# A graph layer on one core: eight register loads made one, and the order of four things at the start

### What does this kernel compute?

```python
h = jnp.maximum(_layernorm(x), 0.0)
edge_input = concatenate([h[src], h[dst], edge_features, coordination[src], coordination[dst]])
messages = silu(edge_input @ mW1 + mb1) @ mW2 + mb2
aggregated = segment_sum(messages, dst, num_segments=n_nodes)
u = silu(concatenate([h, aggregated, coordination]) @ uW1 + ub1)
x = x + layernorm(h + u @ uW2 + ub2) * gamma + beta
```

### Which lines change?

SyncE's eight loads of one register each become one load instruction of eight registers. On GpSimd the gathers of step 0 come ahead of the three loads of gamma, beta and the counting row. On ScalarE, in the iteration where edge step 0's messages are evicted, the normalising of step 1's ends comes ahead of that eviction. On TensorE the idle products of iterations 1 to 3 go from 4, 3, 3 to 5, 2, 4, and one more stands in each of them behind the turning of the ends.

```diff
@@ SyncE, find_windows
-                    return [sp.value_load(first_edge[0:1, bass.ds(N_TILES * soon.n + j, 1)]) for j in range(N_TILES)]
+                    regs = [sp.alloc_register(f"first{next(names)}") for j in range(N_TILES)]
+                    sp.load(regs, first_edge[0:1, bass.ds(N_TILES * soon.n, N_TILES)])
+                    return [sp.snap(r, donate=True, min_val=0, max_val=EDGES_PAD) for r in regs]
@@ GpSimd
-            for dst, source in (
-                    (gamma_row[:, 0, :], gamma.rearrange("(o n) -> o n", o=1).broadcast_to([P, H])),
-                    (beta_row[:, 0, :], beta.rearrange("(o n) -> o n", o=1).broadcast_to([P, H]))):
-                pool.dma_start(dst, source).then_inc(late_loaded, 16)
-            pool.dma_start(iota[:, :, :].rearrange("p j m -> p (j m)"), iota_row.rearrange("(o n) -> o n", o=1).broadcast_to([P, N_STEP])).then_inc(iota_loaded, 16)
-            run_steps(pool, body, scatter)
+            def load_rows():
+                for dst, source in (
+                        (gamma_row[:, 0, :], gamma.rearrange("(o n) -> o n", o=1).broadcast_to([P, H])),
+                        (beta_row[:, 0, :], beta.rearrange("(o n) -> o n", o=1).broadcast_to([P, H]))):
+                    pool.dma_start(dst, source).then_inc(late_loaded, 16)
+                pool.dma_start(iota[:, :, :].rearrange("p j m -> p (j m)"), iota_row.rearrange("(o n) -> o n", o=1).broadcast_to([P, N_STEP])).then_inc(iota_loaded, 16)
+
+            run_steps(pool, body, scatter, load_rows)
@@ TensorE, body
-                    if it.mode != NODES_ONLY and isinstance(it.n, int) and BEFORE_FLAG <= it.n < NODE_LAG:
-                        keep_busy(4 if it.n == BEFORE_FLAG else 3)
+                    early = it.mode != NODES_ONLY and isinstance(it.n, int) and BEFORE_FLAG <= it.n < NODE_LAG
+                    if early:
+                        keep_busy((5, 2, 4)[it.n - BEFORE_FLAG])
                     turn_ends(it.nodes_upto(0))
+                    if early:
+                        keep_busy(1)
                     turn_nodes(it.edges_upto(-1))
@@ ScalarE, body
-                    evict_messages()
-                    norm_ends(range(2 * E_TILES))
+                    if e and isinstance(e.n, int) and e.n == 0:
+                        norm_ends(range(2 * E_TILES))
+                        evict_messages()
+                    else:
+                        evict_messages()
+                        norm_ends(range(2 * E_TILES))
```

More of the change, by code:

```diff
@@ L1 @@
 from contextlib import ExitStack
+from itertools import count
 import concourse.bass as bass
@@ L311, in _ @@
         def _(sp):
+            names = count()
             def load_edges(s):
```

### Where does the old version spend its time?

The page is one execution under the profiler, slowest core; times in us unless marked ns, Lnnn a source line. Parts: engine busy times, 40 slices in busy tenths (PEclk is TensorE's granted clock), DMA queues, the critical chain, the costliest instruction groups (busy, mean ns, idle before and its releaser), DMA issues.

```text
span 686.5 us, 17715 instructions
## 1 busy us (share of the span) xinstructions
PE 622.7 (91%) x3756; PEld 447.0 (65%) x3756; DVE 620.1 (90%) x2905; ACT 546.5 (80%) x1181; POOL 498.4 (73%) x447
## 2 busy tenths in 40 slices
PE   2879999999999999999999999999999999999872
PEld 1346776676676676776776776766766767767652
DVE  4666989999999999999999999999999999998787
ACT  1469998898898888888898898888888898898620
POOL 7777878887787887887777777788787888873100
PEclk9999999999999999999999999999999999999997
DMA  6545566676666666666676676666676676674332
GB/s 147 184 121 141 160 189 182 183 194 182 175 198 183 181 193 181 184 192 178 189 198 170 187 199 171 185 199 172 185 203 168 185 205 176 181 213 132 92 83 96
DMA packets 91988, 119.07 MB, mean 173 GB/s; under 512 B 20250, under 2 KB 65493, under 8 KB 91944
## 3 DMA queue, kind: packets, MB, share of 16 engines
q1 hardware_dynamic: 64436, 43.37, 22.7%
q0 software_dynamic: 12752, 26.57, 20.5%
q10 hardware_dynamic: 14756, 48.66, 18.4%
HBM read 79.63 MB, written 38.70 MB: 172 GB/s over the span
## 4 chain that ended last, share of the span: by engine, by line
DVE 33%; POOL 19%; issue 19%; PE 10%; DMA 10%; ACT 4%; SPq 3%; DVEq 1%; POOLq 0%; ACTq 0%
POOL ends_in L447 18%; DMA ends_in<-in_rows,end_idx 9%; DVE y_out L888 9%; DVE stats L921 6%; DVE stats L911 3%; DVE stats L973 3%; DVE centred L858 3%; DVE stats L972 2%; SPq L388 2%; ACT ends_norm L672 2%; SPq L379 1%; PE ps_hid L598 1%; ACT x_norm L672 1%; PE ps_t L569 1%; PE ps_upd L610 1%
## 5 line engine op out<-in xcount | busy, mean ns | idle before, releaser
L447 POOL DMA_INDIRECT ends_in<-in_rows,end_idx x392 | 384.2, 980 | 113.5 <-issue 105.1
L672 ACT ACTIVATE ends_norm<-ends_in,minus,rstd 128x128 f32<-128x128 f32 x392 | 160.4, 482 | 6.2 <-DVE minus L1025 5.1
L672 ACT ACTIVATE x_norm<-x_in,minus,rstd 128x128 f32<-128x128 f32 x392 | 155.5, 482 | 0.0
L598 PEld LDWEIGHTS ps_hid<-match,msg_in 113*128 113x128 f32 x784 | 99.3, 191 | 83.2 <-DVE match L874 57.2
L470 POOL TENSOR_TENSOR x_beta<-x_in,beta_row 128x1024 f32<-128x1024 f32 x47 | 111.2, 2366 | 36.0 <-DVE y_out L888 20.2
L888 DVE SCALAR_TENSOR_TENSOR y_out<-centred,rstd,x_beta 128x128 f32<-128x128 f32 x392 | 127.9, 335 | 2.7 <-issue 0.4
L598 PE MATMUL ps_hid<-match,msg_in 113*128 113x128 f32 x784 | 108.0, 280 | 21.0 <-DVE match L874 20.8
L766 ACT ACTIVATE hidden_n<-ps_hid,node_bias 128x512 f32<-128x512 f32 x98 | 67.2, 686 | 63.1 <-PE ps_hid L598 59.1
L921 DVE BATCH_NORM_STATS2 stats<-ps_upd 128x6 f32<-128x128 f32 x392 | 109.5, 288 | 3.5 <-issue 2.6
L610 PE MATMUL ps_upd<-w_out,hidden_n 128*128 128x128 f32 x784 | 105.2, 278 | 7.9 <-DVE centred L858 7.9
L858 DVE SCALAR_TENSOR_TENSOR centred<-ps_upd,y_mean,gamma_row 128x128 f32<-128x128 f32 x392 | 107.3, 338 | 0.0
(11 more groups left out here) (92 smaller groups left out, 782.0 us busy)
## 6 DMA issues: line engine op xcount, KB each, us to landing
out<-y_out ACTq DMA_DIRECT2D x48, 512.0 KB, 2.8
x_in<-in_x_steps ACTq DMA_DIRECT2D x44, 512.0 KB, 4.2
msg_in<-msgs SPq DMA_DIRECT2D x392, 56.4 KB
msgs<-msg SPq DMA_DIRECT2D x49, 258.0 KB, 2.7
ends_in<-in_rows,end_idx POOLq DMA_INDIRECT x392
feat_t<-in_attr SPq DMA_DIRECT2D x25, 128.0 KB
x_in<-in_x_steps SPq DMA_DIRECT2D x5, 512.0 KB, 3.6
feat_t<-coords SPq DMA_DIRECT2D x98, 2.0 KB
```

What stands on the lines that cost most here:

```text
L447: nc.gpsimd.indirect_dma_start(out=dst, out_offset=None, in_=rows, in_offset=bass.IndirectOffsetOnAxis(ap=end_idx[s.slot // 2][:, s.slot % ...
L598: last = nc.tensor.matmul(ps_hid[:, cols(j)], msg_in[k.half][0:WINDOW + 1, j, 0:H], match[k.half][0:WINDOW + 1, j, :], start=False, stop=j ...
L672: return nc.scalar.activation(dst, source, function, bias=minus[was][:, c:c + 1], scale=rstd[was][:, c:c + 1])
```

### How fast was the old version?

| what | value |
|---|---|
| median of three runs | 687.73 us (686.38 to 688.04) |
| the profiled execution, time | 688.41 us |
| the profiled execution, span from first to last instruction | 686.5 us |
| busy: PE, DVE, ACT, POOL | 91%, 90%, 80%, 73% of the span |
| mean granted TensorE clock | 0.985 |

### What was predicted before the run?

GpSimd and VectorE were taken to hold each other in a loop, window loads mattering only before 100 and after 590 us. Entry 1.6 + tail 3.2 = 4.8 us off 687.73 gave 682.9, range 680.6 to 686.4.

### What happened to the run time?

The kernel now needs 0.73% less time.

Ten runs of the changed kernel have their median at 681.91 us (679.6 to 684.61), ten of the kernel before at 687.41. The ratio is 0.9927 [0.9908, 0.9946]. The medians differ by 5.5 us and the ratio gives 5.0, where 4.8 was forecast. The profiled execution took 680.75, with a span of 678.9.

A forecast was written before the change was run, and what follows sets the result against it.

The forecast's parts named there:

- a load near 0.8: Sign of being wrong: SyncE's new eight-register load takes near 0.8 us, where about 1.4 was forecast.
- The middle is worth nothing: From 100 to 590 us nobody waits for window loads, so SyncE's earlier window issues were costed at nothing.
- The slower rival: Earlier window transfers hit each middle step's last gather landing, 0.2 us in each of 38 steps; 690.5 us, chance 0.07.
- s = 2.1: SyncE's saving per step: eight loads of 3.5 us replaced by one of 1.4; bounds 0.85 and 2.75.
- Tail 3.2: After 590 us: 1.1 from VectorE's window wait at 630.26 plus 2.1, SyncE's whole saving per step, at 643.04.
- The wait at 630: VectorE's 1.11 us wait for windows at 630.26 in the tail, forecast to vanish.
- Under 1.2 at 643: Sign of being right: VectorE's window wait at 643 in the tail, two waits totalling 3.1 us before, falls under 1.2.
- Entry 1.6: Gain entering the loop, at GpSimd's x_beta of 96.49: taken as 1.6 us, between 1.4 and 2.16.
- The lead of the first gather: GpSimd's first gather, ahead of the three row loads, starts at 2.94 instead of 3.75, 0.8 us earlier.
- the delay of the second step's gathers: Row loads now precede GpSimd's second-step gathers: start 15.55 instead of 14.54, 1.0 us later, bounds 0 and 1.8.
- only 0.3 of slack: ScalarE's x_norm at 51.55 was taken to follow VectorE's coefficients of 51.25, so late gathers start it 0.7 later.
- the swap passes nothing on: ScalarE's second norms ahead of the first eviction, up to 1.8 us earlier, were costed at nothing beyond 0.3 of slack.

The follow-up runs named there:

- head_only: The changed kernel with the eight single loads put back, all edits of the start kept; 686.67 us, ratio 1.0033.
- swap_and_load: The kernel before plus only the one eight-register load and step 1's norms ahead of the eviction; 679.95 us, ratio 0.9905.

### Why was the prediction right?

The time was met, 681.91 for 682.9, and the mechanism at the end of the kernel was the one forecast. Two signs that the prediction had named for being wrong came true all the same: a load near 0.8, and a first gather still at 3.7. And that the sum comes out is in part luck. Between the two profiles of the kernel before and the three of the changed one the tail gave 3.4 and the entry 0.3 of the 5.0; the other 1.3 lies in the middle, which was forecast at nothing and varies by more than that in one program. By steps:

- **The middle is worth nothing.** Right as far as can be told: 496.1 (mean of 495.96, 495.97 and 496.42 in three profiles) against 499.45 and 495.45, and 495.36 in head_only, which also has the eight loads. The slower rival, windows that collide with landing gathers in each step, is excluded: it needed 0.18 a step, 6.8 us, and VectorE's waits for gathers between 100 and 590 us did not grow (8.7 and 6.3 before, 6.3, 5.9 and 6.1 after).
- **s = 2.1.** Right by two errors. The load was mis-sized (0.79, not 1.4), which alone would give 2.7; and the windows' wait for the store just issued was missed, which gives about 0.6 a step of it back (24.1 us in 38). Store to first window: 4.55 to 2.44 at the entry, 2.1 less; 5.26 to 2.77 in the median of the middle, where the eight loads take longer. The prediction had asked what the loads covered only on VectorE's side, not on SyncE's own queue. The Trainium skill, "DMA: Bandwidth & Descriptors", section "Anatomy of one DMA", fits a transfer at 2.0 us and its bytes at 436 GB/s; for the 258 KB of this store that is an estimate of 2.6, and the trace's median from issue to landing is 2.5, though the fit is for transfers that GpSimd issues and SyncE issues this one.
- **Tail 3.2.** Right in sum: 1.67 + 1.73 = 3.4, and 77.83 to 74.44 by the stages. Its two terms were off against each other. The eviction ahead of the last waiting match came 1.74 earlier behind the one before it (13.68 to 11.94), where 1.1 was forecast, and that match 1.66 sooner behind the eviction (10.67 to 9.01), where s = 2.1 was. The wait at 630 vanished, as stated. "Under 1.2 at 643" was wrong: 2.27 is left at 637.13, because VectorE came earlier too, by nearly as much as the windows.
- **Entry 1.6.** The weakest step. The lead of the first gather, 0.8, did not exist (0.04 later); the delay of the second step's gathers was 1.62, not 1.0, near its bound of 1.8. That x_norm at 51.55 has "only 0.3 of slack" behind the coefficients of 51.25 was a wrong reading: in the changed kernel it starts at 51.70, 0.15 later and not 0.7, while the coefficients of 51.25 come at 54.01. So it doesn't use these, but those of the iteration before (41.62 in the kernel before). The delay went another way, through TensorE's idle time and granted clock, to a first node product 1.1 late. That the swap passes nothing on was right here for another reason: the late coefficients eat it. Where they are on time it passes on 1.5 us to the norms at the same clock (31.89 to 30.41, before and swap_and_load). In the first profile the entry is 0.7 ahead; over three profiles the fifth x_beta is at 109.44 against 109.78 (mean of 109.22 and 110.34), so about 0.3, inside the spread.
- **What carries it.** The load: alone 0.995 and 0.991 in its two timings, the whole change 0.9927, 0.9927 and 0.9933. The edits of the start cost without it (head_only) and together add nothing to the time that can be told with it: by the profiles, the moved gathers take away at the entry what the other two give.

What stays open: how much of the 5.0 the middle gave, since one program's middle varies by 4.0; and what makes TensorE's early waits, behind which its clock falls, longer in one execution of a kernel than in another.

### What carries over to other kernels?

An engine that only issues transfers has a program with a length too: sum its waits over the steady state, and if they are a few tenths a step, it is one small edit from being the bound, however little of it counts as busy. When instructions are taken out between two dependent transfers, ask what they covered: the gain ends at the first transfer's landing. A load moved off the front of a queue is moved into the gap behind it; look at what the first instruction there really waits for before counting a lead.

### What did the runs show that I had not expected?

- A register load of eight adjoining words cost 0.79 us, a second load of four 0.30, one word 0.27: the price here is mostly per instruction.
- The first gather starts 0.9 after its indices are there (2.85 against 3.79, and 0.90 behind its wait in all four profiles with the gathers first), where a gather behind another needs 0.30.
- Kernels with the norms behind the eviction reach their first node product up to 4 us later when the granted clock falls in the first edge step (56.84 at 1.00, 60.87 at 0.50).
- Eight single loads behind a store, beside its landing, or ahead of it: 60 us apart (746.28 against 686.03), though no instruction was added.
